# The end of a selective scan: other banks for the last turned state, the last product added by VectorE, output products of the first batch brought forward

### Which function is being tuned?

```python
# x: (2, 1024, 128); d_inner = 256, d_state = 16
def step(h, inp):
    dA_t, dBu_t, C_t = inp
    h = dA_t * h + dBu_t
    y_t = jnp.einsum('bdn,bn->bd', h, C_t)
    return (h, y_t)
_, ys = jax.lax.scan(step, h0, (dA, dBu, C))
y = ys.transpose(1, 0, 2) + u * D
y = y * jax.nn.silu(res)
mixer = y @ W_out
x = _layernorm(x + mixer)
# then, three cycles:
tf = _coupling_net(out, ...)      # gelu, gelu, gelu, sigmoid
out = out + coupling * _twist(out)
```

### What does the change do?

The last turned state (pass 62) is transposed into the even `dA_pair` (banks 0 and 1) in place of `c_pair`, ahead of the wait of pass 61, and the last row of C (pass 63) is spread into `c_pair` one pass earlier. The last product is not added on TensorE: the sum in PSUM is closed after pass 62, VectorE adds the product to it into SBUF and multiplies by the gate. TensorE's output products of the first batch follow the closing of the sum, those of the second wait for the gate. Four small VectorE instructions on weights of the coupling network are moved to the start of the experts. ScalarE loads the table of the gelu right behind the fourth root of the norm.

```diff
--- before.py
+++ after.py
@@ -46,6 +46,7 @@
 SCANS = B * DT * ST_N
 HRING = 4
 TURNED, THROUGH_AT = (2, 4, 6, 8, 10, 12, 14), 5
+LAST_TURNED = SCANS - ST_N + TURNED[-1]
 
 
 def is_turned(k):
@@ -257,6 +258,9 @@
 
         dA_pair, c_pair, y_pair = (pair[0], pair[2]), pair[1], pair[3]
 
+        def turn_pair(k):
+            return dA_pair[k % 2] if k == LAST_TURNED else c_pair
+
         used[0] = 0
         m1 = ar(NTOK).rearrange("p (c n) -> p c n", c=NCH)
         m2 = ar(2 * CH).rearrange("p (g n) -> p g n", g=2)
@@ -1055,7 +1059,7 @@
                         act.wait_ge(s_("turned"), halves_turned(k) - 1 + j // 4)
                     if j == 0:
                         act.wait_ge(s_("turned_weighed"), blocks_weighed(k - 1))
-                    sc.activation(hh[:, k % HRING, j * P:(j + 1) * P], c_pair[:, j * P:(j + 1) * P], ACT.Identity,
+                    sc.activation(hh[:, k % HRING, j * P:(j + 1) * P], turn_pair(k)[:, j * P:(j + 1) * P], ACT.Identity,
                                   scale=c_col[:, b, j, n:n + 1]).then_inc(s_("turned_weighed"), 1)
 
             decay(0)
@@ -1091,6 +1095,8 @@
 
             for gi in range(4):
                 ln_root(act, sc, gi, 8 + gi + 1)
+                if gi == 3:
+                    sc.preload_act_table_set("gelu_and_others")
                 if gi >= 2:
                     copy_x3T(gi - 2)
                 if gi > 0:
@@ -1393,6 +1399,11 @@
                     copy_xeT(0)
                 shared_out(c)
             copy_xeT(1)
+            dve.wait_ge(s_("net_loaded"), NET_LOADS * 16)
+            ch.mark(v.tensor_copy(gw3b[:, :], gw[2][:, 0:1].to_broadcast([32, P])))
+            ch.mark(v.tensor_copy(w4b[:, :], cw4[:, 0:1].to_broadcast([P, P])))
+            ch(v.tensor_scalar(cb4[:, :], cb4[:, :], 0.5, None, ALU.mult))
+            ch(v.tensor_scalar(gb3[:, :], gb3[:, :], 0.5, None, ALU.mult))
             for e in range(EXP):
                 if e + 2 < EXP:
                     copy_xeT(e + 2)
@@ -1503,12 +1514,11 @@
                     finish_y(k // ST_N - 1)
                 if not is_turned(k):
                     weigh(k)
-            finish_y(B * DT - 1)
-            dve.wait_ge(s_("net_loaded"), NET_LOADS * 16)
-            ch.mark(v.tensor_copy(gw3b[:, :], gw[2][:, 0:1].to_broadcast([32, P])))
-            ch.mark(v.tensor_copy(w4b[:, :], cw4[:, 0:1].to_broadcast([P, P])))
-            ch(v.tensor_scalar(cb4[:, :], cb4[:, :], 0.5, None, ALU.mult))
-            ch(v.tensor_scalar(gb3[:, :], gb3[:, :], 0.5, None, ALU.mult))
+            dve.wait_ge(s_("hc_ready"), spread_through(SCANS - 1))
+            dve.wait_ge(s_("y_added"), SCANS - 1)
+            ch(v.tensor_tensor(hh[:, (SCANS - 1) % HRING, :], hh[:, (SCANS - 1) % HRING, :], y_pair[:, :], ALU.add))
+            v.tensor_tensor(gate[:, B * DT - 1, :], gate[:, B * DT - 1, :], hh[:, (SCANS - 1) % HRING, :], ALU.mult)\
+                .then_inc(s_("y_read"), 1)
             for gi in range(4):
                 dve.wait_ge(s_("mixer_out"), gi + 1)
                 xg = xres[:, 4 * gi:4 * gi + 4, :]
@@ -1952,14 +1962,14 @@
             def turn_h(k):
                 pe.wait_ge(s_("h_ready"), k + 1)
                 for j in range(KT):
-                    ins = t.transpose(c_pair[:, j * P:(j + 1) * P], hh[:, k % HRING, j * P:(j + 1) * P], ident[:])
+                    ins = t.transpose(turn_pair(k)[:, j * P:(j + 1) * P], hh[:, k % HRING, j * P:(j + 1) * P], ident[:])
                     if j % 4 == 3:
                         ins.then_inc(s_("turned"), 1)
 
             def add_turned(k):
                 for j in range(KT):
                     ins = t.matmul(y_pair[:, j * P:(j + 1) * P], hh[:, k % HRING, j * P:(j + 1) * P], ident[:],
-                                   start=False, stop=False, is_transpose=True)
+                                   start=False, stop=k == LAST_TURNED and j % 4 == 3, is_transpose=True)
                 ins.then_inc(s_("y_added"), 1)
 
             def add_through(q):
@@ -1982,16 +1992,29 @@
             spread_c(0)
             pe.wait_ge(s_("sp_relu"), 3)
             delta_in(3)
-            for k in range(SCANS):
+            def mixer_product(c):
+                for k in range(4):
+                    at = (c % 2) * CH + k * P
+                    for d in range(DT):
+                        last = t.matmul(bank[c][:, k * P:(k + 1) * P], gate[:, DT * (c // 2) + d, at:at + P], wout[:, d, :],
+                                        start=d == 0, stop=d == DT - 1)
+                last.then_inc(s_("mixer_out"), 1)
+
+            for k in range(SCANS - 1):
+                if k + 1 == LAST_TURNED:
+                    turn_h(k + 1)
                 if is_turned(k):
                     pe.wait_ge(s_("turned_weighed"), blocks_weighed(k))
                 else:
                     pe.wait_ge(s_("hc_ready"), spread_through(k))
-                if k + 1 < SCANS:
-                    if is_turned(k + 1):
-                        turn_h(k + 1)
-                    else:
-                        spread_c(k + 1)
+                if k + 1 == LAST_TURNED:
+                    spread_c(k + 2)
+                elif k == LAST_TURNED:
+                    pass
+                elif is_turned(k + 1):
+                    turn_h(k + 1)
+                else:
+                    spread_c(k + 1)
                 if k == 0:
                     pe.wait_ge(s_("sp_relu"), B * DT)
                 if is_turned(k):
@@ -2000,16 +2023,12 @@
                     add_y(k)
                 if k % ST_N == THROUGH_AT:
                     add_through(k // ST_N)
-            for c in range(NCH):
-                pe.wait_ge(s_("y_read"), DT * (c // 2) + DT)
-                pe.wait_ge(s_("h_ready"), SCANS)
-                pe.wait_ge(s_("hc_ready"), spread_through(SCANS - 1))
-                for k in range(4):
-                    at = (c % 2) * CH + k * P
-                    for d in range(DT):
-                        last = t.matmul(bank[c][:, k * P:(k + 1) * P], gate[:, DT * (c // 2) + d, at:at + P], wout[:, d, :],
-                                        start=d == 0, stop=d == DT - 1)
-                last.then_inc(s_("mixer_out"), 1)
+            pe.wait_ge(s_("y_read"), DT)
+            for c in range(2):
+                mixer_product(c)
+            pe.wait_ge(s_("y_read"), B * DT)
+            for c in range(2, NCH):
+                mixer_product(c)
 
 
             for c in range(NCH):
```

### What does the profiler show before the change?

How to read it: one execution, slowest core, us unless ns; L and a number is a source line. 1 busy time by engine, 2 the same in 40 slices (tenths; PEclk the granted TensorE clock), 3 DMA queues, 4 the chain that set the end, 5 groups by cost and what they waited for, 6 DMA issues and landing times.

```text
span 881.4 us, 12897 instructions
## 1 busy us (share of the span) xinstructions
PE 743.6 (84%) x3956; PEld 326.3 (37%) x3956; DVE 685.8 (78%) x1101; ACT 549.3 (62%) x824; POOL 422.3 (48%) x541
## 2 busy tenths in 40 slices
PE   6469999999999999898899994594887878788882
PEld 3212222222222222235477874241443444345321
DVE  4589999999999999765631110778899999998667
ACT  3228787877778787674424231485777768575764
POOL 4625733333333333200676777205699999981000
PEclk9659999999999999897799998796799999999997
DMA  5631212122222211313012331314346454640131
GB/s 137 185 144 52 54 54 58 55 54 57 57 59 55 55 53 53 83 46 89 24 36 84 100 113 52 96 21 175 124 159 214 146 192 147 206 149 1 48 96 48
DMA packets 56668, 80.06 MB, mean 91 GB/s; under 512 B 18918, under 2 KB 34714, under 8 KB 56614
## 3 DMA queue, kind: packets, MB, share of 16 engines
q1 hardware_dynamic: 44028, 64.56, 24.2%
q0 software_dynamic: 9728, 11.59, 4.8%
q10 hardware_dynamic: 2858, 3.22, 1.1%
HBM read 63.49 MB, written 12.38 MB: 86 GB/s over the span
## 4 chain that ended last, share of the span: by engine, by line
PE 55%; DVE 13%; POOL 11%; issue 9%; ACT 6%; DMA 3%; SPq 2%; ACTq 0%; DVEq 0%; POOLq 0%
PE pair L1710 13%; PE pair L1635 13%; PE pair L1629 9%; POOL arena L810 4%; DVE arena L1480 3%; PE pair L1823 3%; POOL picked_d L754 3%; PE pair L1835 2%; DVE arena L1486 2%; PE pair L1976 2%; POOL arena L739 1%; DVE arena L1219 1%; ACT xres L350 1%; PE pair L1768 1%; ACT arena L1058 1%
## 5 line engine op out<-in xcount | busy, mean ns | idle before, releaser
L1219 DVE TENSOR_REDUCE arena<-pair 128x1 f32<-128x512 f32 x512 | 327.2, 685 | 20.7 <-PE pair L1631 17.3
L869 ACT ACTIVATE arena<-pair 128x1024 f32<-128x1024 f32 x256 | 248.1, 1021 | 89.0 <-PE pair L1635 89.0
L810 POOL TENSOR_TENSOR arena<-arena 128x1024 f32<-128x1024 f32 x64 | 150.6, 2383 | 50.1 <-DVE arena L1471 37.2
L1480 DVE TENSOR_TENSOR_SCAN arena<-pair,arena 128x1024 f32<-128x1024 f32 x64 | 143.5, 2276 | 0.9 <-PE pair L1976 0.6
L1635 PE MATMUL pair<-arena 99*128 99x512 bf16 x512 | 136.3, 389 | 3.1 <-DMA arena<-arena 2.9
L1710 PE MATMUL pair<-arena 128*32 128x512 f32 x1024 | 137.9, 611 | 0.6 <-ACT arena L869 0.6
L1629 PE MATMUL pair<-arena 64*128 64x512 bf16 x256 | 103.3, 403 | 21.0 <-DVE arena L1219 11.8
L1631 PE MATMUL pair<-arena 64*128 64x512 bf16 x256 | 103.3, 404 | 0.0
L633 POOL TENSOR_TENSOR arena<-arena 128x8 bf16<-128x8 f32 x32 | 6.3, 198 | 187.0 <-DVE arena L1222 187.0
L1629 PEld LDWEIGHTS pair<-arena 64*128 64x128 bf16 x256 | 23.8, 93 | 182.6 <-DVE arena L1219 145.1
L1043 ACT ACTIVATE pair<-arena,alog 128x1024 f32<-128x1024 f32 x64 | 72.9, 1149 | 24.9 <-DVE arena L1480 24.9
(11 more groups left out here) (286 smaller groups left out, 1046.1 us busy)
## 6 DMA issues: line engine op xcount, KB each, us to landing
arena<-b_rows_d SPq DMA_DIRECT2D x64, 512.0 KB, 4.3
arena<-in_L_ffn_w SPq DMA_DIRECT2D x16, 256.0 KB, 3.2
arena<-q_parts_d SPq DMA_DIRECT2D x32, 96.0 KB
arena<-q_parts_d POOLq DMA_DIRECT2D x32, 96.0 KB, 2.3
arena<-k_parts_d SPq DMA_DIRECT2D x32, 96.0 KB
arena<-xT SPq DMA_DIRECT2D x12, 256.0 KB
head_out_d<-arena SPq DMA_DIRECT2D x124, 18.0 KB
picked_d<-zero ACTq DMA_DIRECT2D x4, 512.0 KB
```

The lines of the kernel that those rows point to most:

```text
L810: g.tensor_tensor(dBu[:, k % HRING, :], du[:, q, :], Bs[:, k % HRING, :], ALU.mult)\
L869: sc.activation(probs[:, kt % NPROB, :], st_pair[kt % 2][:, :], ACT.Exp, scale=SCALE)\
L1219: v.reduce_max(mx[:, mslot, n // 2, n % 2:n % 2 + 1], ring_bank[item % 3], AX).then_inc(s_("ring_read"), 1)
L1480: v.tensor_tensor_scan(hh[:, k % HRING, :], dA_pair[k % 2][:, :], dBu[:, k % HRING, :], 0.0, ALU.mult, ALU.add)\
```

### How long did it take before?

| | before |
|---|---|
| median of 3 runs | 876.78 us |
| profiled execution: its time / its span | 883.07 / 881.4 us |
| TensorE busy | 743.6 us (84%) |
| VectorE busy | 685.8 us (78%) |
| ScalarE busy | 549.3 us (62%) |
| GpSimd busy | 422.3 us (48%) |
| VectorE scans (L1480), 64 | 143.5 us, 2276 ns each |
| VectorE products with C (L1486), 36 | 43.4 us, 1204 ns each |
| sum of products on TensorE (L1976), 144 | 73.6 us, 636 ns each |

### Did it help?

The edit hardly moved the run time (-0.31%).

The kernel after the change takes 877.01 us (median of 20 runs, 873.33 to 880.01). The kernel before, run between them, takes 879.4 us (20 runs, 874.45 to 883.96). The ratio is 0.9969, with a 95% interval of 0.9955 to 0.9982: about 2.7 us faster, between 1.6 and 4.0 (the two medians lie 2.4 us apart). The forecast of 874.7 us, which stood on a level of 876.78 us, is missed, and so is its range, 873.3 to 876.5.

A forecast was written before the change was run, and what follows sets the result against it. The prediction took one chain through VectorE and TensorE to set the scan's end, up to the first residual. From 876.78 us it took 2.8 off for the earlier residual and added 0.74 for the table: 874.7 us, between 873.3 and 876.5.

The forecast's parts named there:

- The row of C in other banks: Scan's end: the last product loses its 1.49 us wait, starts at about 805.9 and ends near 807.1.
- The sum and the gate on VectorE: Scan's end: two VectorE instructions of about 1.22 us each, leaving VectorE free at about 809.6.
- The products of the first bank in time: Scan's end: TensorE's 16 products take 1.83 us, done at about 809.0, before VectorE is free at about 809.6.
- The four small instructions: Moved from the scan's end to a stage where VectorE waits for TensorE, they cost nothing there.
- The preloaded table as a loss: Passage to the coupling network: 1.28 us load before a copy idle for 0.54 us; 0.74 us lost, nothing gained.
- the first term of the forecast's sum: Whole kernel: the time before the change, taken as 876.78 us.
- The strongest way to the other side: Stages behind absorb the earlier start; only the table's delay and some DMA scatter remain, about 877.5 us; no separate chance given.

### Why the forecast of the gain held and the forecast of the time did not

The main cause of the measured gain is the end of the scan. From VectorE's product of pass 61, the last one ahead of everything that changed there, to its end the kernel needs 76.66 us in place of 78.93: 2.27 us less, in both traces of the change. It consists of 2.96 us gained before the first residual (VectorE's sum of the first output bank with the layer's input) and 0.77 us given back by the preloaded table; the other 0.08 us is within the rounding of the spans. The timed difference, 2.7 us with an interval of 1.6 to 4.0, and 3.5 us (1.8 to 5.3) when it was timed again, holds this number; that both lie somewhat above it is not explained by the traces.

- **The row of C in other banks: 1.46 us, forecast 1.49.** The forecast was that the last product no longer waits for its row. It starts where the scan ends, 805.54 behind 805.51. With the other banks as the only change, the stretch from the product of pass 61 to the first residual fell from 10.04 to 8.57 us.
- **The sum and the gate on VectorE: two instructions of 1.22 and 1.23 us, forecast 1.22 each.** They replace 1.98 us of TensorE, the 1.22 us of the old gate and the passages between the engines. Together with the early products and the move of the small instructions this gave the other 1.50 us; with the small ones put back, 0.87 us of it was left. The forecast had 2.8 us in all for the start of the residual and the trace has 2.96.
- **The products of the first bank in time: right.** The forecast had them done before VectorE is free. They start at 805.63 us, and the residual at 808.42 does not wait for them. With these products held until the last gate the stretch grew by 2.23 us, and the gain of the whole change was gone (78.88 us to the end, 78.93 before).
- **The four small instructions: right, they cost nothing in their new place.** At the start of the experts they add nothing to that stage (111.03 and 111.00 us from the first gather to the next norm, 111.03 before), and put back at the scan's end they cost 0.63 us. In the kernel before, their place there was free as well: they ended at 812.39 us, and the products of the first bank that the residual waited for at 812.42. The same four instructions became dear only when the products came earlier.
- **The preloaded table as a loss: right, 0.77 us where 0.74 was forecast.** The load of 1.28 us stands in front of ScalarE's copy of the second transposed bank, which had 0.54 us of idle time before it. With the load alone taken out, the copy had this idle time again, and the span ended 0.64 us sooner behind the product of pass 61. The load that it replaces, in front of the first gelu, was covered by TensorE's eight matmuls, which keep the next layer waiting either way. The Trainium skill, "ScalarE: Activation LUTs", section "What ACT_TABLE_LOAD costs", puts a switch at about 1.28 us for the load and 1.38 us for a drain, 2.66 us in all. The trace here agrees with the first number and shows nothing of the second: from the end of the root (817.78) to the start of the copy (819.09) it is 1.31 us.

The step that failed is the first term of the forecast's sum, 876.78 - 2.8 + 0.74: the level of 876.78 us, the median of three runs (876.19, 881.16, 876.78). Over twenty runs, these three among them, the same kernel has 879.4 us and reaches from 874.45 to 883.96. From 879.4 the same sum gives 877.3 us, and 877.01 was measured. The range of 3.2 us was narrower than the distance between two of the three runs that it stood on, 5.0 us, and the profiled execution of the kernel before had taken 883.07 us.

The strongest way to the other side, that the stages behind absorb the earlier start and leave about 877.5 us, is near the measured number by an accident of the level only. Its mechanism did not happen: from the copy that the preloaded table delays to the end the kernel took 58.99 us before and 58.91 after, so nothing of the earlier start was lost there.

In the traces the scatter lies ahead of the changed part. At the product of pass 61 the eight traces of these kernels stand anywhere from 799.64 to 804.08 us, though all do the same work up to there but for the four small instructions; behind it, the two kernels that were traced twice (the change, and the change with the four small instructions put back) repeat to 0.03 us. One place of it can be seen in the chain of waits at the start of the third layer. First the kernel before (start us, duration us, what), with the granted clock of the 12 us ahead and of the 8 us around it (stretch, length, busy time and count of TensorE's matmuls, its weight loads, VectorE, ScalarE and GpSimd, then clock, DMA share, GB/s):

```profile
569.25 0.66 PE pair L1861 x4
569.91 1.30 PE pair L1657 x6
571.21 1.72 PE pair L1879 x4
...
556.90:568.90 12.00, 8.20 (x30) 3.30 (x30) 11.55 (x51) 6.42 (x20) 4.90 (x8) 0.77 0.24 61
568.90:576.90 8.00, 7.65 (x30) 4.25 (x31) 5.08 (x18) 6.45 (x12) 0.00 (x0) 1.00 0.01 2
```

Then the kernel before with only the last turned state and the last row of C in other banks, whose instructions are the same here:

```profile
567.29 0.66 PE pair L1865 x4
567.95 2.17 PE pair L1661 x6
570.12 2.53 PE pair L1883 x4
...
554.95:566.95 12.00, 8.18 (x30) 3.31 (x30) 11.55 (x55) 6.21 (x20) 4.70 (x8) 0.73 0.32 82
566.95:574.95 8.00, 7.66 (x26) 3.96 (x27) 3.46 (x16) 4.77 (x11) 0.00 (x0) 0.79 0.01 2
```

The same ten matmuls (the last two rows of each chain) took 3.02 us at a granted clock of 1.00, the level of 2.4 GHz, and 4.70 us where the stretch had 0.79, a part of it at 1.2 GHz. In the 12 us ahead TensorE had been busy for 8.20 and 8.18 us at 0.77 and 0.73. These 1.68 us then reach the scan undiminished: the second trace is 1.96 us ahead of the first where these chains begin, and 0.27 us ahead at the first scan (605.79 against 606.06). The Trainium skill, "TensorE: Matmul & The Clock Gate", section "What's actually happening", says that "the default state is throttled, and activity releases the throttle", and that the number of slow matmuls at a kernel's start varies from run to run. The two traces agree in kind, here in the middle of a kernel, with 1.68 us between two executions of the same instructions. How much of the scatter of the times comes from such places was not added up.

### What carries over to other kernels?

A wait that the last pass of a loop has only because all passes share a buffer can be lifted for that pass alone, if the end leaves other buffers free: here 1.47 of 10.04 us. When a chain gets shorter, what ran in its shade does not stay free; the four instructions that cost nothing before cost 0.63 us after, and a table loaded early costs its full time minus the idle time in front of what it now delays (1.28 - 0.54 us, measured 0.77). And for a forecast in microseconds the range must hold the scatter of the level: the forecast ratio was 0.9977, the measured ones 0.9969 and 0.996, both with intervals that hold it, while the forecast time was missed.

### What did the runs show of the hardware that was not expected?

One build of the kernel had a lower mean granted clock than the others in both sessions: with four instructions of 0.6 us in another place the median stood 4.7 us higher on the same chip, at a mean granted clock of 0.9265 against 0.9329, while the traces put 0.67 us of it (77.33 against 76.66) behind the change. Among the builds the clock alone does not order the times: the change without the table load had 0.931 and 877.58 us, and the change with the first batch's products held back 0.933 and 880.58 us. Where the rest arises, and whether another build with the four in that place would show it, was not tried.
